# The general path of an expert layer: one table-led loop of 17 turns in place of written-out passes

## What was changed

SyncE, ScalarE and GpSimd get the general path as one loop of 17 turns. Each turn reads the expert's number and the first row from a table `plan` on the chip. Two GpSimd operations fill its middle at the start; VectorE writes its first and last columns, those of the busiest expert, in the routing. The pass itself (`expert`) is unchanged on every engine, and so are the programs of TensorE, and of VectorE but for the table.

```diff
+        plan = sb("plan", [P, 2, MORE + 1], I32)
...
+        planned = sem("planned")
...
             more = sp.value_load(over[0:1, 0:1], min_val=0, max_val=1)
             expert(NE - 1, NE - 1, busiest, busiest * C + SLOTS)
             with sp.If(more > 0):
-                expert(NE, busiest, 0, SLOTS)
-                for r in range(1, ROUNDS):
-                    with sp.Fori(0, NE - 1) as e:
-                        expert(r * NE + e + 1, e, e + 1, (e + 1) * C + r * SLOTS)
-                    if r + 1 < ROUNDS:
-                        expert(r * NE + NE, NE - 1, 0, (r + 1) * SLOTS)
-                    else:
-                        expert(r * NE + NE, NE - 1, busiest, busiest * C + SLOTS)
+                with sp.Fori(0, MORE) as i:
+                    e = sp.value_load(plan[0:1, 0, bass.ds(i, 1)], min_val=0, max_val=NE - 1)
+                    e_next = sp.value_load(plan[0:1, 0, bass.ds(i + 1, 1)], min_val=0, max_val=NE - 1)
+                    row = sp.value_load(plan[0:1, 1, bass.ds(i + 1, 1)], min_val=0, max_val=NE * C - SLOTS)
+                    expert(i + NE, e, e_next, row)
             expert(more * MORE + NE, busiest, None, None)
...
+            for i, step in enumerate((1, C)):
+                pool.iota(plan[:, i, 1:MORE].rearrange("p (r e) -> p r e", e=NE), pattern=[[i * SLOTS, ROUNDS - 1], [step, NE]],
+                          base=i * SLOTS, channel_multiplier=0).then_inc(planned, 1)
             pool.wait_ge(consts, 15)
...
             with pool.If(more > 0):
-                expert(NE, NE)
-                for r in range(1, ROUNDS):
-                    with pool.Fori(0, NE) as e:
-                        expert(r * NE + e + 1, e)
+                with pool.Fori(0, MORE) as i:
+                    expert(i + NE, pool.value_load(plan[0:1, 0, bass.ds(i, 1)], min_val=0, max_val=NE - 1))
...
             act.wait_ge(busy_ready, 4)
-            busiest = act.value_load(extra[0:1, 0:1], min_val=0, max_val=NE - 1)
             more = act.value_load(over[0:1, 0:1], min_val=0, max_val=1)
             with act.If(more > 0):
-                expert(NE, busiest * C + SLOTS)
-                for r in range(1, ROUNDS):
-                    with act.Fori(0, NE) as e:
-                        expert(r * NE + e + 1, e * C + r * SLOTS)
+                with act.Fori(0, MORE) as i:
+                    expert(i + NE, act.value_load(plan[0:1, 1, bass.ds(i, 1)], min_val=0, max_val=NE * C - SLOTS))
             expert(more * MORE + NE, None)
...
             link(dve.tensor_copy(small[:, 62:63], busy_i[:, 0:1]))
+            dve.wait_ge(planned, 2)
+            for i in (0, MORE):
+                dve.tensor_copy(plan[:, 0, i:i + 1], small[:, 62:63])
+                dve.tensor_scalar(plan[:, 1, i:i + 1], small[:, 62:63], float(C), float(SLOTS), ALU.mult, ALU.add)
             dve.tensor_copy(extra[:, :], busy_i[:, 0:1]).then_inc(busy_ready, 1)
```

## The program it belongs to

```python
logits = jnp.einsum('bsh,he->bse', x, Wr) + br
probs = jax.nn.softmax(logits, axis=-1)
top_p, top_i = jax.lax.top_k(probs, 2)
cw = jnp.sum(jax.nn.one_hot(top_i, 8) * top_p[..., None], axis=-2)
h = jax.nn.relu(jnp.einsum('bsh,ehd->bsed', x, W1) + b1)     # 1024 -> 2048, per expert
y = jnp.einsum('bsed,edh->bseh', h, W2) + b2                 # 2048 -> 1024
out = jnp.einsum('bseh,bse->bsh', y, cw)
```

## The kernel as it stood

| | before |
|---|---|
| time, median of 3 runs | 1039.12 us |
| span of the profiled execution | 1040.6 us |
| TensorE busy | 996.6 us (96%) |
| VectorE busy | 775.1 us (74%) |
| ScalarE busy | 635.5 us (61%) |
| GpSimd busy | 145.0 us (14%) |
| weight transfers of the expert layer | 144 of 512 KB and 72 of 1024 KB |
| TensorE's share of the chain that ended last | 78% |

### Profiler output for the unedited kernel

One profiled execution on the slowest core, in us unless ns is written; L12 is line 12 of the kernel. 1 busy time (PEld: TensorE's weight loads), 2 busy tenths in 40 slices (PEclk: granted clock), 3 DMA queues, 4 the chain that ended last, 5 costly groups with the idle time before them and its releaser, 6 DMA issues.

```text
span 1040.6 us, 15023 instructions
## 1 busy us (share of the span) xinstructions
PE 996.6 (96%) x5191; PEld 848.5 (82%) x5227; DVE 775.1 (74%) x1078; ACT 635.5 (61%) x825; POOL 145.0 (14%) x185
## 2 busy tenths in 40 slices
PE   4999999999999999989999899999999999999898
PEld 4898999888889899978788778788787878788675
DVE  7446888867585869767753788888887878788487
ACT  4357777523322133879952667777777787778472
POOL 3003242410001002243320300000000000000013
PEclk9999999999999999989999899999999999999989
DMA  9562342456546763211105499999999999999886
GB/s 313 168 183 83 100 113 70 126 147 173 166 142 182 213 177 117 82 41 42 41 7 201 182 349 381 386 357 371 378 372 374 374 381 359 363 380 385 298 315 232
DMA packets 140508, 237.33 MB, mean 228 GB/s; under 512 B 6908, under 2 KB 48124, under 8 KB 137892
## 3 DMA queue, kind: packets, MB, share of 16 engines
q1 hardware_dynamic: 135780, 225.91, 63.5%
q0 software_dynamic: 1760, 6.37, 1.6%
q10 hardware_dynamic: 2912, 4.34, 1.1%
HBM read 206.56 MB, written 30.03 MB: 227 GB/s over the span
## 4 chain that ended last, share of the span: by engine, by line
PE 78%; DVE 9%; ACT 7%; DMA 3%; issue 2%; SPq 0%; POOL 0%; ACTq 0%; DVEq 0%; POOLq 0%
PE bank L1322 35%; PE bank L971 5%; PE bank L973 5%; PE bank L972 5%; PE bank L985 4%; PE bank L987 4%; PE bank L986 4%; PE bank L1204 2%; DVE wlo L1397 2%; DMA raw<-in_wffn 2%; PE bank L1121 2%; ACT dense L743 2%; PE bank L1048 2%; PE bank L1218 2%; PE bank L1309 1%
## 5 line engine op out<-in xcount | busy, mean ns | idle before, releaser
L1701 DVE TENSOR_TENSOR wlo<-raw,whi 128x2048 fp32r<-128x2048 f32 x72 | 164.6, 2289 | 28.3 <-ACT whi L869 27.9
L869 ACT ACTIVATE a_all<-raw 128x2048 fp32r<-128x2048 f32 x72 | 138.1, 1918 | 52.5 <-DMA raw<-in_wffn 29.0
L869 ACT ACTIVATE whi<-raw 128x2048 fp32r<-128x2048 f32 x72 | 137.9, 1916 | 42.4 <-DMA raw<-in_wffn 23.5
L1397 DVE TENSOR_TENSOR wlo<-raw,whi 128x1024 fp32r<-128x1024 f32 (+1 forms) x72 | 110.4, 1539 | 49.6 <-ACT whi L658 48.4
L658 ACT ACTIVATE whi<-raw 128x1024 fp32r<-128x1024 f32 (+1 forms) x72 | 89.0, 1242 | 90.8 <-PE bank L973 47.7
L1701 DVE TENSOR_TENSOR t_all<-raw,a_all 128x2048 fp32r<-128x2048 f32 x36 | 82.5, 2293 | 40.8 <-ACT a_all L869 40.6
L971 PE MATMUL bank<-a_all,whi 128*128 128x384 f32 x320 | 109.5, 342 | 0.2 <-DVE t_all L1473 0.2
L1322 PE MATMUL bank<-a_all,xg 128*128 128x512 f32 x360 | 106.7, 410 | 1.0 <-DVE t_all L1701 1.0
L973 PE MATMUL bank<-a_all,wlo 128*128 128x384 f32 x320 | 107.2, 335 | 0.0
L972 PE MATMUL bank<-a_all,whi 128*128 128x384 f32 x320 | 107.1, 335 | 0.0
L1322 PE MATMUL bank<-whi,t_all 128*128 128x512 f32 x288 | 100.4, 410 | 0.0
(11 more groups left out here) (276 smaller groups left out, 2041.5 us busy)
## 6 DMA issues: line engine op xcount, KB each, us to landing
raw<-in_wffn SPq DMA_DIRECT2D x144, 512.0 KB
raw<-in_wffn SPq DMA_DIRECT2D x72, 1024.0 KB
raw<-in_wall SPq DMA_DIRECT2D x28, 1024.0 KB
raw<-in_wall SPq DMA_DIRECT2D x32, 512.0 KB
yrows<-zero SPq DMA_DIRECT2D x24, 512.0 KB, 7.0
y_rows<-zero SPq DMA_DIRECT2D x8, 1024.0 KB, 8.7
dense<-yrows SPq DMA_DIRECT2D x8, 512.0 KB, 7.9
y_rows<-dense ACTq DMA_DIRECT2D x16, 256.0 KB, 5.6
```

Of the source, the lines that this page charges most:

```text
L869: act.activation(hi_ring[u % RAW], raw[:, u % RAW, :], ACT.Copy).then_inc(hi_done, 2)
L1397: dve.tensor_tensor(ring(wlo, k), part(k), ring(whi, k).bitcast(F32), ALU.subtract).then_inc(lo_done, width(k))
L1701: dve.tensor_tensor(lo_ring[u % RAW], raw[:, u % RAW, :], hi_ring[u % RAW].bitcast(F32), ALU.subtract)\
```

## A guess before measuring

TensorE was taken to set the pace, with idle time and clock at the branch bounding the gain at 8.7 us. The sum 1039.1 - 7 + 0.6 gave about 1033 us; predicted 1033.0, range 1030.0 to 1039.8.

## Timing with the edit

About level: a run takes 0.46% less time than it did.

The kernel with the loops takes 1035.26 us (median of 6 runs, 1033.72 to 1038.43), against 1040.01 us before (6 runs, 1039.11 to 1041.12). The ratio is 0.9954, 95% interval 0.9942 to 0.9966: faster by 4.8 us by the medians, 0.46%. Every run of the kernel after lies under the lowest of the kernel before.

What follows compares the result with a forecast made beforehand.

Steps and rivals of the forecast that it cites:

- Both gaps are the loading of code from a far target, and one pass to skip is near enough: Before the last pass, SyncE's 5.31 us and ScalarE's late copy were read as code loads; a one-pass target should be already fetched.
- What counts is ScalarE's gap: At the branch before the last pass, 7 to 7.5 us of the 8.7 us bound was said to hang on ScalarE.
- A gap of less than some 4 us on ScalarE is hidden: At ScalarE's branch before the last pass, a gap under some 4 us was claimed to be covered by TensorE's queue.
- The gain is 7 us: Before the last pass, TensorE's 4.86 us wait for ScalarE plus its slow restart, estimated 7 to 7.5 us, 7 in the sum.
- The table in the routing costs 0.6 us at most: Four narrow VectorE operations added in the routing, ahead of the first experts' weights; a like one takes 0.15 us.
- The way to the other side: Shorter jump still misses, ScalarE's fetch queues behind SyncE's earlier weights, TensorE waits 2 us longer: about 1041.5 us; slower 0.14.

## Looking back

### Why the kernel became faster, and where the prediction held

The forecast was 1033.0 us, in a range of 1030.0 to 1039.8; the kernel takes 1035.26 us.

**The main cause.** ScalarE jumps over the general path's code ahead of the last pass. With three passes written out, the code behind the jump had to be loaded: 7.1 us passed between the branch and the next instruction, TensorE ran out of work, waited 4.86 us for ScalarE's copy of the first hidden block, and resumed slowly. With one loop the jump takes 0.5 us and TensorE doesn't wait for ScalarE there. This is shown by putting ScalarE's written-out passes back alone: 1041.03 us, ratio to the kernel before 1.0004 (0.9989 to 1.0019), so all of the gain is ScalarE's. It is also shown by splitting its one loop in two, which writes nothing out and only lengthens the jump: 1040.33 us, ratio 0.9995, with two loads of code inside the 4.4 us behind the branch, where the short jump has none. The Trainium skill, "Runtime: NRT & Kernel Launch", section "Instruction fetch mechanics", says that a taken branch whose target is outside the pages held forces a fetch before execution goes on; the traces agree, with 4.4 to 7.1 us where a fetch is seen and 0.5 us where none is.

**Step by step.**

- *Both gaps are the loading of code from a far target, and one pass to skip is near enough:* held. ScalarE's gap went from 7.1 to 0.5 us, SyncE's from 5.3 to 0.5.
- *What counts is ScalarE's gap:* held. SyncE's written-out passes put back alone brought its 5.7 us back and left the time at 1035.67 us, ratio 0.9947, as with both loops. SyncE sends four units of weights ahead of its branch, and ScalarE had three of them still to finish when it stopped; the stop cost TensorE a wait of 1.7 us, which came in place of its own 1.7 us behind its branch. The chain of waits of the kernel before ran through SyncE's stop of 5.31 us and an 8.17 us transfer behind it, and not through ScalarE's branch, yet taking away SyncE's stop alone gained nothing: 1041.03 us. The two gaps do add up a little: the last pass took 63.6 us with ScalarE's jump long, 59.5 with SyncE's, 65.1 with both, 58.8 with neither.
- *A gap of less than some 4 us on ScalarE is hidden:* hardly tried, as the gap that came about is 0.5 us. ScalarE is idle for 2.75 us there and TensorE's waits show nothing from it. But the place that the forecast looked at is not the one that counts: with ScalarE's loop in two, TensorE, which stops for 2.5 us at its own branch first, doesn't wait for ScalarE's first copy after a gap of 4.4 us either, and the gap still cost as much as the written-out passes did, mostly as a 3.3 us wait of TensorE for the last unit of weights, 50 us later, and a slow restart behind it.
- *The gain is 7 us:* ScalarE's part had this size, but the sum left a loss out. The part was 4.86 us of idle time and the slow restart behind it, seen in the chain of the kernel before, with two usual rows of it below:

```profile
990.29 1.11 PE bank L1309 x4
991.41 7.66 PE bank L1322 x24
...
1005.25 0.44 PE bank L1309 x4
1005.69 5.77 PE bank L1322 x24
```

The restart took 1.11 us for 4 transposes in place of 0.44, and 7.66 for 24 products in place of 5.77: 2.6 us. Together 7.4 us. What was left out is TensorE's own branch, put at nothing. Its stop grew from 0.47 to 1.71 us, by 1.2 us, and 7.4 - 1.2 = 6.2 us is what the last pass gained (6.3 us measured). Without any branch the stop is gone. The traces show what it waits for: one load of code of 16 KB on queue 8 comes behind TensorE's branch, and where TensorE stops, it goes on 1.2 to 1.5 us after that load has ended (975.68 and 977.15 us before, 977.71 and 979.21 after). The load began 2.0 us after TensorE's branch before, when SyncE stood, and 1.5 us after it with SyncE's written-out passes put back alone, where TensorE didn't stop. Where SyncE sends on it began later: 3.2 us after the branch in the kernel after, 4.1 with ScalarE written out and 4.2 with its loop in two, and the stops were 1.7, 2.1 and 2.5 us. So the weights that SyncE now sends without a pause delay TensorE's code, as far as one execution of each kernel shows it.
- *The table in the routing costs 0.6 us at most:* too high. In the trace after, its four operations start at 590.75 us and the next one at 591.00: 0.25 us in all.
- *The rest of the difference:* the last pass gained 6.3 us, the medians differ by 4.8. In the profiled executions the last pass begins 0.8 us later after than before, so the spans differ by 5.5 us, and in the kernels tried it begins anywhere from 972.9 to 976.3 us, behind code that hardly differs. In the window of 620 to 668 us, in the first passes of the loop, TensorE is busy for 47.38 us after and for 48.00 before. The 6 runs after spread over 4.7 us, the 6 before over 2. Whether the part ahead of the last pass is really slower after, or the profiled executions just differ, stays open. The 1033.0 us that was named also started from 1039.1 us, where the larger set of runs of before has 1040.0.
- *The way to the other side: even the short jump needs a load of code on ScalarE, which then stands behind the weights that SyncE sends sooner, for some 1041.5 us:* did not come about, as no load lies in ScalarE's gap of 0.5 us. Its second half did come about in small, on TensorE, by the 1.2 us above.

### What to carry to other kernels

Code that isn't run can still cost time: what counts is how far an engine must jump over it, and whether another engine is waiting on the first instruction behind the jump. Look, ahead of the stage behind an untaken branch, for idle time that nothing releases ("issue", or a releaser that had long been done), and for loads of code inside it. Shorten the jump first on the engine whose next result the bottleneck needs; on SyncE, which runs well ahead of it, a stop of 5.7 us left the time as it was here. The chain of waits named SyncE's stop in the kernel before, and only putting back one engine's code at a time showed which jump was paid for.

### What was not expected of the hardware

- The time of a code load was not fixed. Behind ScalarE's branch the gap was 4.4 us with its loop in two, 5.3 with its passes written out again and 7.1 in the kernel before, with 175, some 218 and 216 instructions jumped over, so it doesn't follow the distance. Each gap holds two loads of 0.3 to 0.4 us, and what differs most is the time from the branch to the start of the first: 2.1, 2.6 and 4.8 us. In the shortest of them the DMA engines moved 1.66 MB in the same 4.4 us, 381 GB/s, and the loads were 2 packets among 864.
- A delay at the start of a pass was paid at its end. With ScalarE's loop in two, ScalarE's copy of the last unit of weights starts 49.2 us after the start of the last pass, where the kernel after has 41.9. TensorE lost 2.5 us at the start of the last pass and 3.3 us some 50 us later:

```profile
1028.46 0.50 PE L1321 MATMUL bank<-a_all,t_all 128*128 128x512 f32 x1 [3.34 <-DVE t_all L1700]
```

- TensorE's clock fell to its lower level (1.2 GHz) behind some stops and not behind others. Before the change, two stretches of 4 us, which hold the end of the 4.86 us of idle time and the restart, have a mean of 0.57 and 0.58 of the full clock. With ScalarE written out, 1.9 us near the end were followed by 4 us at 0.62, and with its loop in two, 3.3 us there by 5 us at 0.66. The stops at the start of the last pass, 1.7 us in the kernel after and 2.5 us with the loop in two, left the mean of their 48 us at 1.00.
